# Graph convolution and experts on one core: every third built adjacency block is evicted by VectorE instead of ScalarE

## What was changed

The 48 banks of a body are counted in order. Those that fall on the third of the three PSUM banks are copied by VectorE (`tensor_copy`) and counted on a semaphore `third_bank_in_place`; ScalarE copies the others and counts them on `blocks_in_place`. `pe_build` waits on the semaphore of its bank; the store and the apply wait on both. Layer two is untouched. Per body VectorE gets banks 2, 5, 8, ..., 47: for j = 0 of batches 1, 2, 4, 5, 7; for j = 1 of batches 0, 2, 3, 5, 6; for j = 2 of batches 0, 1, 3, 4, 6, 7. In VectorE's order they stand between the one-hot batches, those of batches 6 and 7 behind the sum with the own row.

```diff
--- before.py
+++ after.py
@@ -1712,6 +1712,7 @@
             s_hot = sem("build_operands_ready")
             s_built = sem("blocks_built")
             s_block = sem("blocks_in_place")
+            s_third = sem("third_bank_in_place")
             s_apply = sem("dense_tile_applied")
             s_kept = sem("adjacency_stored")
             s_own = sem("near_own_loaded")
@@ -1732,6 +1733,17 @@
             def build_bank(j, b, side):
                 return build_banks[(2 * (j * BATCHES + b) + side) % len(build_banks)]
 
+            def place_of(i, j, b, side):
+
+                turn, which = divmod(2 * (j * BATCHES + b) + side, len(build_banks))
+                return i * (2 * BATCHES) + turn, which
+
+            def blocks_by(i, j):
+
+                turn, more = divmod(2 * BATCHES * (j + 1), len(build_banks))
+                turns = i * (2 * BATCHES) + turn
+                return turns * 2 + more, turns
+
 
 
             def dense_tile(i, j):
@@ -1812,7 +1824,11 @@
                 first = i * (6 * BATCHES) + (j * 2 * BATCHES + 2 * b)
                 pe.wait_ge(s_hot, first + 2)
                 for side in range(2):
-                    wait_for(pe, s_block, first + (side - 2))
+                    turn, which = place_of(i, j, b, side)
+                    if which == 2:
+                        wait_for(pe, s_third, turn)
+                    else:
+                        wait_for(pe, s_block, turn * 2 + (which - 1))
                     for w in range(DENSE_BATCH // 2):
                         q = side * (DENSE_BATCH // 2) + w
                         last = nc.tensor.matmul(build_bank(j, b, side)[:, w * 2 * TILES:(w + 1) * 2 * TILES],
@@ -1827,16 +1843,31 @@
                     wait_for(act, s_apply, d)
                     wait_for(act, s_kept, i * 32 + (16 if j == 2 else 0))
                 for side in range(2):
-                    act.wait_ge(s_built, first + (side + 1))
-                    nodes = slice((2 * b + side) * DENSE_BATCH, (2 * b + side + 1) * DENSE_BATCH)
-                    nc.scalar.activation(adjacency[:, :, nodes].rearrange("p h n -> p n h"),
-                                         build_bank(j, b, side)[:, 0:DENSE_BATCH * TILES]
-                                         .rearrange("p (n h) -> p n h", h=TILES),
-                                         ACT.Copy).then_inc(s_block, 1)
+                    if place_of(i, j, b, side)[1] != 2:
+                        act.wait_ge(s_built, first + (side + 1))
+                        nc.scalar.activation(*block_copy(j, b, side), ACT.Copy).then_inc(s_block, 1)
+
+            def block_copy(j, b, side):
+                nodes = slice((2 * b + side) * DENSE_BATCH, (2 * b + side + 1) * DENSE_BATCH)
+                return (adjacency[:, :, nodes].rearrange("p h n -> p n h"),
+                        build_bank(j, b, side)[:, 0:DENSE_BATCH * TILES].rearrange("p (n h) -> p n h", h=TILES))
+
+            def dve_block(dve, i, j, b):
+                d = i * 3 + j
+                first = i * (6 * BATCHES) + (j * 2 * BATCHES + 2 * b)
+                if b == 0:
+                    wait_for(dve, s_apply, d)
+                    wait_for(dve, s_kept, i * 32 + (16 if j == 2 else 0))
+                for side in range(2):
+                    if place_of(i, j, b, side)[1] == 2:
+                        dve.wait_ge(s_built, first + (side + 1))
+                        dve.sem_inc(s_turn_dve, 1)
+                        nc.vector.tensor_copy(*block_copy(j, b, side)).then_inc(s_third, 1)
 
             def sp_keep(sp, i, j):
                 d, m = i * 3 + j, dense_tile(i, j)
-                sp.wait_ge(s_block, d * (2 * BATCHES) + 2 * BATCHES)
+                sp.wait_ge(s_block, blocks_by(i, j)[0])
+                sp.wait_ge(s_third, blocks_by(i, j)[1])
                 sp.dma_start(blocks_dram[bass.ds(m - GATHERED_2, 1), :, :].rearrange("o p n -> (o p) n"),
                              adjacency[:].rearrange("p h n -> p (h n)")).then_inc(s_kept, 16)
 
@@ -1844,7 +1875,8 @@
                 d = i * 3 + j
                 pe.wait_ge(s_own, i * (6 * 16) + (32 * j + 16))
                 wait_for(pe, s_relu, i * 6 + RELU_BEFORE[j])
-                pe.wait_ge(s_block, d * (2 * BATCHES) + 2 * BATCHES)
+                pe.wait_ge(s_block, blocks_by(i, j)[0])
+                pe.wait_ge(s_third, blocks_by(i, j)[1])
                 nc.tensor.matmul(apply_p, blank[:, 0:P], blank[:], start=True, stop=False)
                 for k in range(HALF):
                     last = nc.tensor.matmul(apply_p[:, k * P:(k + 1) * P], own_row[:, k * P:(k + 1) * P], ident[:],
@@ -1962,22 +1994,30 @@
                     e.dve_place(dve, group_of(i, SLOTS, s + 1))
                     if s % 3 == 0:
                         dve_hot(dve, i, j, 2)
+                        dve_block(dve, i, j, 0)
                         e.dve_add(dve, g)
                         if r:
                             dve_bias(dve, r)
+                        dve_block(dve, i, j, 1)
                         dve_hot(dve, i, j, 3)
+                        dve_block(dve, i, j, 2)
                         dve_hot(dve, i, j, 4)
                     if s % 3 == 1:
                         dense = rows_in(i, s - 1)
                         dve_hot(dve, i, j, 5)
+                        dve_block(dve, i, j, 3)
                         e.dve_add(dve, g)
                         if dense:
                             dve_self_loops(dve, dense)
+                        dve_block(dve, i, j, 4)
                         dve_hot(dve, i, j, 6)
+                        dve_block(dve, i, j, 5)
                         dve_hot(dve, i, j, 7)
                     if s % 3 == 2:
                         if r:
                             dve_own(dve, r, i * SLOTS + (s - 1))
+                        dve_block(dve, i, j, 6)
+                        dve_block(dve, i, j, 7)
                         dve_pair_weights(dve, *dense_after(i, j, 1))
                         dve_record_at(dve, *dense_after(i, j, 2))
                         e.dve_add(dve, g)
```

## The program it belongs to

```python
def gcn_layer(h, W, b):
    h = h @ W.T + b
    msg = norm * h[row]                      # norm = dinv[row] * ew * dinv[col]
    out = jax.ops.segment_sum(msg, col, num_segments=n)
    return jax.nn.relu(out)
x = x + gcn_layer(gcn_layer(layernorm(x), W1, b1), W2, b2)
x = x + moe_ffn(layernorm(x))                # 8 experts, top 2, gelu
```

## The kernel as it stood

| what | value |
|---|---|
| time, median of 3 runs | 2860.27 us (2849.11 to 2862.09) |
| the profiled execution's own time | 2862.12 us |
| its span in the profile | 2860.0 us |
| TensorE matmul busy | 2635.5 us (92%) |
| VectorE busy | 1321.0 us (46%) |
| ScalarE busy | 986.4 us (34%) |
| GpSimd busy | 1920.9 us (67%) |
| mean granted TensorE clock | 0.964 |

### Its profile

How to read it: one execution, slowest core, us unless ns; L and a number is a source line. 1 busy time by engine, 2 the same in 40 slices (tenths; PEclk the granted TensorE clock), 3 DMA queues, 4 the chain that set the end, 5 groups by cost and what they waited for, 6 DMA issues and landing times.

```text
span 2860.0 us, 61660 instructions
## 1 busy us (share of the span) xinstructions
PE 2635.5 (92%) x22088; PEld 2323.7 (81%) x22088; DVE 1321.0 (46%) x3224; ACT 986.4 (34%) x2036; POOL 1920.9 (67%) x1991
## 2 busy tenths in 40 slices
PE   4869999999999999999679999999999999999997
PEld 3659888888988888888568888888888888888876
DVE  8344644546465554645314444444444444444443
ACT  2532323324232332423103333334343334334343
POOL 3157765656666665666577777777777777777773
PEclk8779999999999999999879999999999999999999
DMA  5135444443535353444675545455555545455442
GB/s 167 57 109 159 158 151 138 140 150 116 184 96 199 95 184 102 153 146 140 229 235 154 162 143 159 149 153 153 151 154 148 162 144 159 146 157 150 144 116 58
DMA packets 192394, 419.85 MB, mean 147 GB/s; under 512 B 62999, under 2 KB 113823, under 8 KB 190195
## 3 DMA queue, kind: packets, MB, share of 16 engines
q0 software_dynamic: 94128, 257.16, 30.6%
q1 hardware_dynamic: 78579, 142.59, 15.2%
q10 hardware_dynamic: 19536, 17.86, 1.9%
HBM read 345.12 MB, written 72.33 MB: 146 GB/s over the span
## 4 chain that ended last, share of the span: by engine, by line
POOL 36%; issue 12%; PE 2%; POOLq 0%; DMA 0%; ACT 0%; DVE 0%; ACTq 0%
POOL ring L1614 36%; PE bank L2178 1%; PE bank L1373 0%; PE bank L1354 0%; DMA ring<-table,idx 0%; POOLq L93 0%; PE bank L1657 0%; POOLq L1612 0%; PE bank L1667 0%; POOLq L2287 0%; POOLq L2247 0%; ACT L1311 0%; DVE buf_a L1381 0%; PE bank L2166 0%; ACT hidden L1364 0%
## 5 line engine op out<-in xcount | busy, mean ns | idle before, releaser
L1614 POOL DMA_INDIRECT ring<-table,idx x1936 | 1865.3, 963 | 762.3 <-issue 593.1
L1857 PE MATMUL bank<-adjacency_tile,rows 128*128 128x128 f32 x4704 | 535.9, 276 | 0.0
L1857 PEld LDWEIGHTS bank<-adjacency_tile,rows 128*128 128x128 f32 x4704 | 533.0, 193 | 0.0
L1818 PE MATMUL bank<-weights_by_block,source_low_hot 128*128 128x98 f32 x3072 | 385.0, 280 | 62.6 <-ACT adjacency_tile L1832 30.6
L1818 PEld LDWEIGHTS bank<-weights_by_block,source_low_hot 128*128 128x128 f32 x3072 | 364.2, 194 | 94.1 <-ACT adjacency_tile L1832 34.4
L1373 PE MATMUL bank<-moe_w_sb,hidden 128*128 128x256 f32 x1568 | 415.3, 390 | 2.2 <-ACT hidden L1364 2.2
L1354 PE MATMUL bank<-buf_a,moe_w_sb 128*128 128x128 f32 x3136 | 416.0, 279 | 0.0
L1354 PEld LDWEIGHTS bank<-buf_a,moe_w_sb 128*128 128x128 f32 x3136 | 396.4, 193 | 10.2
L1364 ACT ACTIVATE hidden<-bank,moe_b_sb 128x128 f32<-128x128 f32 x784 | 240.4, 365 | 408.5 <-PE bank L1354 407.8
L1644 ACT ACTIVATE sum_rows<-bank 128x256 f32<-128x256 f32 x176 | 67.6, 384 | 909.2 <-PE bank L1657 909.2
L2178 PE MATMUL bank<-adjacency_piece,rows 128*128 128x128 f32 x3136 | 375.5, 276 | 0.0
(11 more groups left out here) (210 smaller groups left out, 1848.3 us busy)
## 6 DMA issues: line engine op xcount, KB each, us to landing
adjacency<-adjacency_tile SPq DMA_DIRECT2D x16, 3136.0 KB
adjacency_piece<-adjacency SPq DMA_DIRECT2D x80, 512.0 KB
ring<-table,idx POOLq DMA_INDIRECT x1936
adjacency_piece<-adjacency SPq DMA_DIRECT2D x16, 576.0 KB
rows<-in_x SPq DMA_DIRECT2D x7, 896.0 KB, 12.6
table<-rows SPq DMA_DIRECT2D x7, 896.0 KB, 4.1
buf_a<-table SPq DMA_DIRECT2D x49, 128.0 KB
table<-buf_a ACTq DMA_DIRECT2D x49, 128.0 KB
```

The costliest lines, as they stand in the source:

```text
L1614: nc.gpsimd.indirect_dma_start(ring[:, g.slot * GROUP + c, :], None, table, bass.IndirectOffsetOnAxis(ap=idx[:, layer, g.lane, c:c + 1], a ...
L1818: last = nc.tensor.matmul(build_bank(j, b, side)[:, w * 2 * TILES:(w + 1) * 2 * TILES], low_hot[:, b % 2, q], spread_w[:, b % 2, q].rearra ...
L1857: last = nc.tensor.matmul(apply_p[:, k * P:(k + 1) * P], rows[:, h, k * P:(k + 1) * P], adjacency[:, h, :], start=False, stop=(h == TILES ...
```

## A guess before measuring

The prediction took VectorE's chain up to the own-row sum to bound layer one's build phase. 24 tiles x 4 copies x 0.62 us = 60 us, with a little off for slacks, gave 2918 us, range 2892 to 2950 us.

## Measured

Change in run time: +4.0%.

The changed kernel takes 2968.38 us (median, 2965.17 to 2989.24) against 2861.18 us: a ratio of 1.0398, 95% interval 1.0342 to 1.0454. It is slower by 107 us; the forecast was 2918 us, 2892 to 2950 us. Nearly all of it arises in layer one; from the last build release to the end of the kernel both traces show 1514 to 1516 us.

A forecast was written before the change was run, and what follows sets the result against it.

The forecast's parts named there:

- What bounds the build phase: Layer one's build phase: VectorE's gapless 18.3 us chain to the own-row sum sets it; the wait charged to ScalarE is its end.
- the other side that the prediction named: Layer one's build: ScalarE's bank release a cause itself; 1.27 us off each of 24 tiles, 30 us, 2830 us; faster chance 0.05.
- The price of a copy: VectorE's chain, four evictions per tile: 0.62 us each estimated, 60 us in all; 53 us at 0.555, 83 us at 0.86.
- small slacks and one position ... take a little off: Build phase: small slacks and one position where VectorE empties batch 6's bank reduce the copies' 60 us a little; no size given.
- The position that was to help: One tile position of a body: VectorE itself empties batch 6's bank ahead of the relu, taking a little off; no separate size.

## Looking back

### Why the prediction was right in its direction and wrong in its size

**The main cause.** The kernel is slower because VectorE, the tighter engine of the build phase, was given four evictions per tile inside the chain that the phase ends on; they are 64 of the 107 us. The chain is VectorE's work from its first operation after an apply to the end of its sum with the own row. With an equal load on VectorE alone, and no bank changing hands, the kernel before went from 2866.68 to 2969.25 us. Of these 103 us, 65 us are the operations themselves (the chain went from 18.3 or 18.6 to 21.0 or 21.3 us in each of 24 tiles), and the rest comes from TensorE's clock falling in the longer idles; spare products in these idles took 62 us off again. That this kernel ends so near the changed one, at 2968.38 us, is chance: there the clock costs more, and here waits come on top, as told below.

**What bounds the build phase: right.** The prediction said that VectorE's chain from its release to the sum with the own row sets the phase, and that the wait charged to ScalarE is the end of that chain. In tiles j = 0 and 1 of the changed kernel the chain grew by 2.9 and 2.7 us, and TensorE's wait behind it stayed (1.19 us, before 1.27 us). When VectorE copied 8 elements of each bank in place of 392, so that ScalarE was relieved and VectorE hardly loaded, the kernel still took 2910.46 us against 2866.68 us, and in tiles j = 0 and 1 the shortest time from the end of the chain to the apply was 4.18 us, before 4.17. So the other side that the prediction named, 30 us won by relieving ScalarE, had no ground.

**The price of a copy: near enough for the sum, partly by luck.** Assumed were 0.62 us, as a place between 0.555 and 0.86 us, all of them busy times. A copy is busy for 0.82 us, near the upper bound, but it delays the next operation by only 0.66 to 0.70 us; that the two differ was not in the prediction. 24 x 4 x 0.67 us = 64 us against 60 us forecast. ScalarE's copy of the same shape takes 0.86 us, and VectorE's copy of 256 elements without the strided write 0.42 us. The Trainium skill ("VectorE: DVE Perf Modes", "Why PSUM operands drop a tier") says that a PSUM operand in fp32 leaves VectorE at its base rate; both copies have one, so the step from 0.42 to 0.82 us for half as many elements more is not due to that. That it is due to the strided write was not tried.

**The failed step: "small slacks and one position ... take a little off".** The prediction closed its sum there, with the time of the copies and nothing beside them, at 2918 us. On balance nothing came off, and three things came on top. Per body of three tiles the kernel grew by 13.8 us, 110 us for eight bodies by the traces; the copies are 8.0 us of it, 64 us in all. Call the time from the end of the chain to the apply's first product the tail.

1. *Waits for each other over a bank*, in tiles j = 2: the chains grew by 2.9 us per body beyond the copies, 23 us in all, all but 0.3 of the 2.9 us in tiles j = 2. VectorE empties the bank of batch 3 only after the one-hots of batch 5, while TensorE needs that bank for the second half of batch 4; in one tile it stood for 3.16 us, and VectorE then for 2.10 us on the half that had not been built. With these copies one place earlier the chain of those tiles fell from 23.6 to 21.25 us. With copies of 8 elements in place of 392 it was 21.5 us, against 18.7 and 19.1 us in the other tiles: order makes this wait, not load. The prediction priced each copy, and never asked who needs the bank before the copy's turn comes.
2. *The clock.* Over the stretch of 800 to 1200 us the granted clock went from 0.99 to 0.94. TensorE's idles grew with VectorE's chain, and the end of the build and the start of the apply then often ran at 1.2 GHz: the same four matmul records took 2.07 and not 1.13 us. In tiles j = 0 and 1 tail and apply are 1.8 us per body longer than before, 15 us in all; with spare products in the idles of the changed kernel tail and apply of these tiles came back to 4.2 and 26.25 us, and the kernel took 2947.93 us. The Trainium skill ("TensorE: Matmul & The Clock Gate", "HAM oscillation — how this bites in real kernels") tells of a kernel whose TensorE drops to half its clock in the wait between two bursts of products, every time. The traces agree that idles cost the clock: 0.94 was granted in the changed kernel, 0.98 with most of its idles filled, and 1.00 with an equal load on VectorE alone and TensorE's idles filled. They differ in the "every time": in the kernel before TensorE stood 1.27 us ahead of the last build, and the tail still took its full-clock 4.17 or 4.18 us in 13 of 23 tiles.
3. *The position that was to help.* In tiles j = 2 VectorE empties the bank of batch 6 ahead of the relu, and the prediction took that for a small gain. TensorE's wait ahead of the last build did go from 1.27 us to between 0.26 and 0.43 us in six of eight tiles. But VectorE has a second copy there, of the last bank. It waits for that build, and the pair weights that TensorE needs stand behind it: TensorE waits 1.40 us for them, which it did not before. Where the clock was at its full level, the tail of these tiles took 5.18 us against 4.18 us before. With what little the clock adds there, tail and apply of these tiles are 8 us longer in all.

**Why freeing the bank earlier brought so little.** VectorE's copies of batches 0 and 3, put ahead of the one-hots of batches 2 and 5, took 19 us off the chains of tiles j = 2. Yet the time went only from 2968.38 to 2961.37 us, and the intervals overlap. Tails and applies grew by 1.0 us per body meanwhile. By the granted clock of the two traces, the time at 1.2 GHz in a body's chains fell from 9.3 to 4.9 us, and that in its tails and applies rose from 8.6 to 12.0 us, so the clock's loss moved to where TensorE has the most to do. No run kept the clock up in this kernel, so this is read from the trace and not shown by an experiment.

### What to carry to other kernels

Before moving work to the engine that looks free, find which engine the phase ends on: ScalarE's wait here was the end of VectorE's chain, and VectorE, 46% busy on average, had no gap in the 18 us of a tile that count. When an engine takes over part of a rotation of buffers, go through its program order for each buffer, and ask whether its turn comes before the producer needs the buffer again. Where TensorE is near its limit, add to every new idle what the clock loses behind it; with an equal load on VectorE alone it was some 37 us on top of 65 us.

### What the runs showed of the hardware that was not expected

- The clock fell behind short idles. With an equal load on VectorE and no bank handed over, TensorE was busy for 361.83 of 400 us and its idles in one build phase were 0.5, 1.6, 1.1 and 1.5 us; the granted clock was 0.93, against 0.99 in the kernel before, where TensorE was busy for 374.95 of 400 us.
- Adding work can win time: 13 products of 128x128 per tile, 0.28 us each, in idles of TensorE made a kernel 62 us faster (2969.25 to 2906.78 us). The kernel before has such idles too, and by the time from the end of the chain to VectorE's next release it loses some 21 us to them; filling them there was not tried.
- A VectorE copy of 128x392 from PSUM with a strided write is busy for 0.82 us, but its successor starts after 0.66 us.
